# A two-layer attention and routed feed-forward kernel: the matmuls on a zero tile in layer 0's batch loop are left out

### What is the reference?

```python
# attention: one head
query = layernorm(x) @ Wq + bq
key, value = ctx @ Wk + bk, ctx @ Wv + bv
weights = softmax(query @ key.T / sqrt(128))
x = x + weights @ value
# router, on the layernorm of the new x
logits = xf @ Wg
top_vals, top_idx = top_k(logits, 2)
gate_score = softmax(top_vals)
# experts: out += (gelu(layernorm_e(xf) @ fc1[e] + b1) @ fc2[e] + b2) * gate * alpha[e]
```

### What does the change do?

All seven `meanwhile` stages are taken out of the `steps` call of layer 0. The order of all other instructions is the same.

```diff
             setup()
             idle = bank[7]
-            steps((turn_probs0, 1), meanwhile(2, idle, 1),
+            steps((turn_probs0, 1),
                   (attend0, 1),
                   (lambda b: turn_r(0, b), 2),
-                  (lambda b: logits(0, b), 2), meanwhile(2, idle, 2),
+                  (lambda b: logits(0, b), 2),
                   (turn_a0, 0),
-                  (project_q0, 0), meanwhile(5, idle, 2),
-                  (lambda b: rank(0, b), 2), meanwhile(2, idle, 0),
+                  (project_q0, 0),
+                  (lambda b: rank(0, b), 2),
                   (scores0, 0),
-                  (prepare, 1), meanwhile(8, idle, 1))
+                  (prepare, 1))
             count_experts(0)
```

### What does the profiler show before the change?

The page is one execution under the profiler, slowest core; times in us unless marked ns, Lnnn a source line. Parts: engine busy times, 40 slices in busy tenths (PEclk is TensorE's granted clock), DMA queues, the critical chain, the costliest instruction groups (busy, mean ns, idle before and its releaser), DMA issues.

```text
span 408.6 us, 8991 instructions
## 1 busy us (share of the span) xinstructions
PE 309.5 (76%) x2076; PEld 236.5 (58%) x2077; DVE 254.8 (62%) x832; ACT 190.3 (47%) x416; POOL 210.1 (51%) x345
## 2 busy tenths in 40 slices
PE   8668877269999999258789899885009999999910
PEld 4334434139999999113456675442006998999900
DVE  4477786326777776155988768776403766777725
ACT  3535422136777777212566741566004665666500
POOL 5352877725777777370100002287761767777730
PEclk9899996569999999868899999899558999999975
DMA  5998111311222221160000000011312222222228
GB/s 138 304 361 295 47 49 54 100 53 49 74 60 62 70 64 51 37 172 0 1 2 0 2 0 2 7 48 54 101 60 46 54 60 62 62 58 66 59 77 234
DMA packets 39162, 31.61 MB, mean 77 GB/s; under 512 B 5353, under 2 KB 32970, under 8 KB 39138
## 3 DMA queue, kind: packets, MB, share of 16 engines
q1 hardware_dynamic: 30364, 20.70, 17.9%
q0 software_dynamic: 4544, 8.54, 6.2%
q10 hardware_dynamic: 4230, 2.10, 2.0%
HBM read 20.52 MB, written 11.70 MB: 79 GB/s over the span
## 4 chain that ended last, share of the span: by engine, by line
PE 50%; DVE 14%; POOL 11%; DMA 9%; issue 7%; ACT 7%; SPq 2%; DVEq 0%; ACTq 0%; POOLq 0%
PE bank L612 16%; PE bank L623 15%; POOL sent L433 8%; PE bank L472 4%; DMA back<-contrib 3%; PE bank L659 2%; DMA contrib<-y_out,meta 2%; PE bank L603 2%; PE bank L676 2%; PE bank L511 2%; PE bank L553 2%; DVE bn L977 1%; DMA xs<-sent 1%; DVE sc L1260 1%; DVE max_all L1255 1%
## 5 line engine op out<-in xcount | busy, mean ns | idle before, releaser
L405 POOL DMA_INDIRECT contrib<-y_out,meta x78 | 83.4, 1069 | 30.1 <-issue 29.6
L1192 DVE TENSOR_TENSOR hid<-bank,staged 128x512 f32<-128x512 f32 x78 | 53.9, 692 | 62.8 <-PE bank L612 62.7
L472 PE MATMUL bank<-nothing 128*128 128x512 bf16 x193 | 58.1, 436 | 44.0 <-DMA sent<-row,slot 32.5
L623 PE MATMUL bank<-w,hid 128*128 x624 | 84.4, 278 | 2.3 <-ACT hid L865 2.3
L612 PE MATMUL bank<-xT,staged 128*128 128x128 f32 x624 | 84.0, 278 | 0.0
L433 POOL DMA_INDIRECT sent<-row,slot x64 | 62.7, 980 | 29.8 <-issue 17.4
L623 PEld LDWEIGHTS bank<-w,hid 128*128 128x128 f32 x624 | 75.8, 192 | 3.7 <-issue 3.1
L612 PEld LDWEIGHTS bank<-xT,staged 128*128 128x128 f32 x624 | 75.9, 192 | 2.2 <-DVE hid L1192 1.1
L865 ACT ACTIVATE hid<-hid 128x512 f32<-128x512 f32 x78 | 49.2, 631 | 29.6 <-DVE hid L1192 29.5
L472 PEld LDWEIGHTS bank<-nothing 128*128 128x128 bf16 x193 | 20.5, 114 | 69.3 <-issue 48.4
L1184 DVE COPY staged<-table 128x646 f32 (+1 forms) x78 | 40.0, 512 | 14.2 <-issue 13.1
(11 more groups left out here) (196 smaller groups left out, 432.6 us busy)
## 6 DMA issues: line engine op xcount, KB each, us to landing
xs<-sent SPq DMA_DIRECT2D x78, 66.0 KB
table<-in_L_ffn_fc_w SPq DMA_DIRECT2D x1, 2048.0 KB, 9.0
table<-in_L_ffn_we SPq DMA_DIRECT2D x1, 2048.0 KB, 10.4
back<-contrib SPq DMA_DIRECT2D x8, 256.0 KB, 5.8
back<-contrib ACTq DMA_DIRECT2D x8, 256.0 KB, 6.8
contrib<-y_out,meta POOLq DMA_INDIRECT x78
sent<-pad_tile SPq DMA_DIRECT2D x18, 66.0 KB
sent<-row,slot POOLq DMA_INDIRECT x64, 2.3
```

Source lines behind the costliest of these rows:

```text
L405: pool.indirect_dma_start(out=contrib[l], out_offset=bass.IndirectOffsetOnAxis(ap=meta[:, s, 0:1].bitcast(I32), axis=0), in_=y_out[:, s, : ...
L472: mm(dst[:, :].rearrange("p (o q) -> p o q", o=4), nothing[:, :], nothing[:, :].unsqueeze(1).broadcast_to([P, 4, P]), start=True, stop=True)
L623: m = mm(bank[4 + h][:, 0:D], hid[:, h, P * f:P * (f + 1)], w2[l][:, one(e), f, :].rearrange("p o d -> p (o d)"), start=(f == 0), stop=(f ...
L1192: v.tensor_tensor(hid[:, h, :].rearrange("p (f q) -> p f q", f=FC), bank[2 + h][:, :].rearrange("p (f q) -> p f q", f=FC), staged[:, c % S ...
```

### How fast was the old version?

| what | value |
|---|---|
| time, median of 3 runs | 412.49 us |
| the 3 runs | 411.02, 412.49, 420.68 us |
| span of the profiled execution (it has no time of its own beside the span) | 408.6 us |
| TensorE busy over the span | 309.5 us (76%) |
| matmuls on the zero tile, all of the kernel | x193, 58.1 us busy |
| GpSimd's row scatters, both layers | x64, 62.7 us busy |
| mean granted TensorE clock over the span | 0.892 |
| granted clock at 20 to 60 us, in stretches of 5 us | 0.96, then 1.00 in all |
| granted clock at 60:65 and in each stretch of 65 to 85 us | 0.98, then 0.50 |
| TensorE busy at 75 to 85 us | 0.00 us |

### What was predicted before the run?

GpSimd's scatters were taken to bound layer 0's batch loop; 3 us lost against 1.3 us saved for batch 0's row, and batch 2's drift of about 5 us less 2.9 us slack, each gave about 2 us later: 414.5 us, range 410.0 to 419.0.

### Faster or slower?

The kernel now needs 1.7% more time.

The changed kernel took 420.79 us (median of 6 runs, 416.94 to 423.32 us), the kernel before 412.53 us (median of 6, 410.39 to 420.76 us). The ratio is 1.0171, with a 95% interval of 1.0097 to 1.0246. So the change made the kernel slower by some 1.7%. Both kernels have executions that are disturbed and longer, which the ratio leaves out; the profiled one of the changed kernel (span 421.5 us) is such an execution, so its parts are shown here only up to the start of the feed-forward part, and a second trace of the same kernel (span 418.0 us, the first experiment) stands beside it.

A forecast was written before the change was run, and what follows sets the result against it.

The forecast's parts named there:

- What bounds the loop: Layer 0's batch loop: GpSimd's 32 scatters, one each 1.26 us, set the end; the feed-forward part waits for all.
- half clock in roughly half of the loop: Layer 0's batch loop: TensorE expected at half clock for about half of it, since the gaps grow.
- batch 2's row drift by about 5 us: Layer 0's batch loop: batch 2's row comes about 5 us later, of which its slack takes 2.9 us.
- nearly all of about 6 us: A loop step holds about 6 us of real matmuls; at half clock nearly all of that is added.
- The slack: Batch 2's row ends at 60.55 us and is wanted at 63.41 us, a slack of 2.9 us.
- The worst case: Half clock all through layer 0's batch loop, said to add about 6 us.
- The term for batch 0's row: Way to the first scatter: half clock adds about 3 us, against 1.3 us saved.
- The feed-forward parts and layer 1 stay as they are: Everything after layer 0's batch loop: claimed to be unchanged.
- The saving of 1.3 us: At an unchanged clock, without short matmuls delaying real work, the first scatter starts about 1.3 us earlier.
- The 0.4 us for the pair ahead of the probabilities' product: Layer 0's loop: two short matmuls before that product were said to cost about 0.4 us more.

The follow-up runs named there:

- the first experiment: The changed kernel run once more with no edit, to get the trace of a fast execution; 420.58 us (4 runs), ratio 1.0187 to the kernel before.

### Why was the prediction wrong?

**What was forecast and what came.** I forecast 414.5 us, in a range of 410 to 419 us. The measured 420.79 us lies above the range. The direction was right, slower, and so was the mechanism; its size was not.

**What bounds the loop: right.** The forecast said that GpSimd's 32 scatters, 1.26 us apart, set the end of the stage, and that the change counts only through the time at which rows are ready. In both traces of the changed kernel the scatters stay mostly 1.26 us apart, and their lateness comes from three waits for rows: in the trace with a span of 418.0 us it is 4.54 us at the first scatter, and 2.44 and 1.40 us more at the first ones of batches 1 and 2. Together this is 8.38 us, and the last scatter is 8.30 us late.

**The main cause: the clock.** Without the zero matmuls the mean granted clock over 15 to 70 us fell from 0.92 to 0.54 (0.59 in the other trace). A step with all of its matmuls at half clock took 14.6 us, against 11.3 to 11.6 us before. That it is the clock and not something else about the removed work is shown by the kernel in which the zero matmuls stood at other places, only where TensorE waits: the clock stayed at 1.00 from 15 to 68 us, a step took 10.8 us, the last scatter came 1.97 us earlier than before, and the kernel took 411.57 us. Two cases of half clock with zero matmuls in place say the same: with only the eight at a step's end left out, a step with a mean clock of 0.52 over its first 12.4 us took 16.05 us, and with only the five ahead of the ranking left out, the third step began 2.7 us later, after 14 us at a mean clock of 0.51 for 0.88, with the same instructions as before up to there. The Trainium skill, "TensorE: Matmul & The Clock Gate", section "HAM oscillation — how this bites in real kernels", describes a kernel whose clock fell again in each wait for a DMA between its bursts of matmuls. The traces here agree in kind only: the clock stayed low in a loop whose matmuls alternate with waits of 0.35 to 4.0 us, for ScalarE and VectorE.

**The step that failed: "half clock in roughly half of the loop".** From 15 to 70 us it was at half for 82% (mean clock 0.59) and over 90% (0.54) of the time, in two traces. From the trace of before I had one case of a fall, after 2.8 us of idle time, and took the loop's real matmuls to be dense enough to win the clock back half of the time. They weren't. With only the eight zero matmuls at the end of a step kept, the mean was 0.72 and the kernel took 417.90 us (ratio 1.0078, 1.0029 to 1.0128); with only those eight left out it was 0.77 and 418.12 us (1.0138, 1.0045 to 1.0231). So neither the eight alone nor the eleven others alone hold the clock, and with each of them part of the loss remains.

What that made of the sum: the forecast let batch 2's row drift by about 5 us. It came 7.4 and 10.4 us later than before in the two traces of the changed kernel; about 2.05 us of that was slack, and the scatter that wants it came 5.35 and 8.36 us late. The size of a step's loss was off as well, the other way. The forecast put it at nearly all of about 6 us; a step at half clock was 3.0 to 3.3 us longer than one of before, since its real matmuls grew by 4.7 us (6.5 to 11.2 us, each group's busy time added up) and the fillers that had stood in the way were gone. And the sums did not follow their own terms: 6 us a step for half of the loop is 3 us a step, but only 3 us were taken for the whole way to batch 0's row, near the end of the third step, and 2 us for the two steps behind it.

**The slack was overstated, and one was left out.** These are the rows of batches 0 and 1 in the kernel before, and the first scatter of batch 1:

```profile
38.44 0.18 DVE L1148 TENSOR_TENSOR row<-gate,alpha_of 128x8 f32<-128x8 f32 x1
...
49.79 0.17 DVE L1148 TENSOR_TENSOR row<-gate,alpha_of 128x8 f32<-128x8 f32 x1
...
51.62 0.96 POOL L433 DMA_INDIRECT sent<-row,slot  x1 [0.30 <-issue]
```

I let batch 2's row drift by 2.9 us for nothing, counted from the end of the row to the start of the scatter that wants it. But where GpSimd does wait for a row, the scatter starts 0.8 to 1.0 us after the row is ready (row of batch 0 ready at 38.62 us, scatter at 39.58 us), so only about 2 us of it were slack. Batch 1's row, which I didn't price, was ready at 49.96 us for a scatter at 51.62 us: a margin of 1.66 us, of which some 0.8 us could be used. At 3.0 to 3.3 us a step of drift, both ran out.

**The worst case was no worst case.** I put half clock throughout at 6 us more. That is twice the 3 us for batch 0's row; the rows behind it, which go on drifting, are not in it. The second trace of the changed kernel, at 0.54, lost 8.3 us at the last scatter alone. The term for batch 0's row was 3 us less 1.3 us saved; the first scatter was 4.54 us late in that trace and 3.15 us in the other. As the same instructions reached the third step at times 2.7 us apart, only the sum is certain to have been too small.

**"The feed-forward parts and layer 1 stay as they are": nearly.** The feed-forward part of layer 0 ran at half clock for longer at its start. Its first matmul of the down projection came 9.27 us behind the last scatter, against 8.60 us. With 24 zero matmuls ahead of that wait it was 8.41 us. That makes 0.7 us more; 8.3 + 0.7 us are 9.0 of the 9.4 us between the spans, 418.0 and 408.6 us. Layer 1's attention was at the pace of before in that trace (48.2 us from its first score matmul to its last, against 48.0 us). In other traces it is at half clock for longer and takes 53 to 60 us, in the changed kernel and in kernels with 8 or 14 of the 19 zero matmuls of a step; how much of the medians that makes was not separated.

**The saving of 1.3 us was partly there.** With the clock held and no filler in front of ready work the first scatter came 1.67 us earlier. Of this, 1.3 us is one product and four transposes that ran at full clock (1.12 us for 2.06 us, 0.60 us for 1.04 us), a start 0.24 us later works against it, and about 0.6 us is left for the fillers. The trace of before gives the same: the picks were ready 0.67 us ahead of the ranking (36.10 and 36.77 us), where the forecast read some 0.8 us. The 0.4 us for the pair ahead of the probabilities' product don't show: from turning the probabilities to the product took 0.90 us with the pair and 0.88 and 0.87 us without, in the loop's second step. The five zero matmuls ahead of the ranking, charged with most of the saving of 1.3 us, cost nothing in the whole time that could be measured: without them alone the kernel took 414.30 us, a ratio of 1.0026 (0.9977 to 1.0075).

### What carries over to other kernels?

A filler on TensorE is priced by the clock that it holds, not by its own busy time: before taking one out, count the idle time that would be left between the real matmuls over a whole period, and assume half clock throughout unless a trace shows the real work holding the clock by itself. If fillers are to be cheaper, move them to the waits that end on another engine, and leave the places where real work is already ready; here that brought the last scatter 1.97 us forward, but in the whole time no gain that is clear of noise (ratio 0.9956, 0.9908 to 1.0004). When a queue on another engine absorbs lateness, take its slack from a case in which that engine did wait, so that the time from signal to start is not counted as slack, and check the slack of each item.

### What did the runs show of the hardware that was not expected?

The half-clock stretches aren't fixed by the program. Over 20 to 25 and 25 to 30 us the mean granted clock was 0.96 and 1.00 in the trace of the kernel before, and 0.50 and 0.52 in that of a kernel whose instructions are the same up to there (only the five zero matmuls ahead of the ranking are left out, the first of which would stand at 38 us). The Trainium skill, "TensorE: Matmul & The Clock Gate", section "What's actually happening", says that one and the same kernel starts with more or fewer matmuls at half clock from run to run. The traces agree in kind; here it is a stretch inside the kernel that varies.

Busy records do not make full clock certain. In the changed kernel's first trace, in layer 1's attention, TensorE was busy for 20.09 of 21.00 us and stayed at half clock all along (0.51):

```profile
202.00:223.00 21.00, 20.09 (x64) 13.99 (x63) 13.88 (x41) 8.46 (x19) 1.01 (x1) 0.51 0.00 0
```

The work there is fp32 score matmuls, matmuls with 36 columns and transposes. The kernel before did work of the same kind at full clock (1.00 over 202 to 225 us, TensorE busy for 20.30 of 23.00 us). Why the clock stayed low in one and not in the other stays open.
